# Turning a bf16 adjacency mask by transposing DMAs instead of TensorE and ScalarE, in twenty of 32 graphs of a four-layer graph network

### What is the reference?

```python
def _L0_gnn_ref(h, W, a, adj):
    Wh = h @ W
    e = _leaky((Wh @ a1)[:, :, None] + (Wh @ a2)[:, None, :])
    e = jnp.where(adj > 0, e, -9e15)
    attention = softmax(e, axis=1)
    return _leaky(jnp.einsum('bij,bjf->bif', attention, Wh))
...
h = jnp.maximum(_layernorm(x), 0.0)
x = x + _L0_gnn_ref(h, L0_gnn_W, L0_gnn_a, adj)
h = jnp.maximum(_layernorm(x), 0.0)
x = x + _L1_gnn_ref(h, adj, Wq, Wk, Wv, Wo)     # 8-head attention, softmax over the last axis, mask adj
h = jnp.maximum(_layernorm(x), 0.0)
x = x + _L2_gnn_ref(adj, h, ...)                # two graph attention layers (4 heads, then 1), softmax over axis 1,
                                                # mask (adj > 0) | eye
h = jnp.maximum(_layernorm(x), 0.0)
x = x + _L3_gnn_ref(h, adj, ...)                # one head, softmax over the last axis, mask adj + eye
```

### What does the change do?

For graphs 6 to 25 a new step of SyncE, `mtd`, waits for `masks` and issues two DMAs with transpose=True, one for each 128x256 tile of the mask; they write `mask_t` directly. TensorE's `mt` and ScalarE's `mtE` are left out for those graphs, and `z0` waits for the DMAs' semaphore in place of ScalarE's. The first six and the last six graphs keep the old way. `mtd` stands in the queue's order after `aj` and ahead of `wr2`. The step `dn`, which opens the diagonal of the mask, now waits for all eight score steps of layer 1 by name in place of the last alone. The tables of planned times gain an entry for `mtd` and are otherwise as before.

```diff
@@ -144,7 +144,8 @@
                 ("sc4", 493.91), ("sc5", 494.21), ("sc6", 501.24), ("sc7", 501.24), ("rs2", 513.58), ("nm2", 513.6),
                 ("b2", 540.4), ("sc2_1", 553.37), ("sc2_0", 565.35), ("dn", 578.05), ("sb2b", 587.27),
                 ("rs3", 602.1), ("sb3b", 620.71)),
-            "SP": (("xi", 367.81), ("aj", 408.27), ("wr2", 527.75), ("br2", 528.58), ("store", 644.35)),
+            "SP": (("xi", 367.81), ("aj", 408.27), ("mtd", 449.0), ("wr2", 527.75), ("br2", 528.58),
+                ("store", 644.35)),
         }
         START = (0.0, 38.38, 77.3, 115.92, 154.1, 193.01, 231.45, 270.05, 308.72, 347.24, 385.85, 424.45, 463.05,
             501.6, 540.19, 578.74, 617.34, 655.98, 694.51, 733.07, 771.7, 810.23, 848.84, 887.42, 925.9, 964.69,
...
@@ -280,6 +282,8 @@
             ("tz2b", 29): 4, ("ou3", 29): 3, ("pj3", 30): 15, ("tz2_0", 31): 6, ("tz3b", 30): 5, ("rw4", 31): 33,
            
         }
+
+        BY_PE = (*range(6), *range(G - 6, G))
 
         ONE, TWO = 1, 2
         FILLS = {
@@ -306,6 +310,8 @@
 
         def turns(who):
             for _, g, _, name in sorted((planned(name, g), g, tau[name], name) for name, _ in TIMES[who] for g in range(G)):
+                if name in (("mtd",) if g in BY_PE else ("mt", "mtE")):
+                    continue
                 if g == 0 if name in ONCE else g >= len(SLOTS) or name not in ("xi", "aj"):
                     yield name, g
 
@@ -352,6 +358,7 @@
 
         w0_in, w1_in, w2_in = sem("w0_in"), sem("w1_in"), sem("w2_in")
         qk_in, v_in, o_in, rows_in = sem("qk_in"), sem("v_in"), sem("o_in"), sem("rows_in")
+        mask_turned = sems("mask_turned")
         ident_made = sem("ident_made")
         columns_made = sem("columns_made")
         adj_loaded, x_loaded, stored = sems("adj_loaded"), sems("x_loaded"), sems("stored")
@@ -433,6 +440,11 @@
                     load_adj(g)
                 elif name == "xi":
                     load_x(g)
+                elif name == "mtd":
+                    sp.wait_ge(pool_steps[s], at["masks", g])
+                    for r in range(T):
+                        sp.dma_start(mask_t[s][:, :, r * P:(r + 1) * P], mask_n[s][:, r, :], transpose=True).then_inc(
+                            mask_turned[s], 16)
                 elif name == "wr2":
                     sp.wait_ge(dve_steps[s], at["xv0", g])
                     sp.wait_ge(dve_steps[s], at["xv1", g])
@@ -520,7 +532,8 @@
                     pool.wait_ge(dve_steps[s], at["z0", g])
                     open_diagonal(s, mask_t[s])
                 elif name == "dn":
-                    pool.wait_ge(dve_steps[s], at["z1_7", g])
+                    for h in range(HEADS1):
+                        pool.wait_ge(dve_steps[s], at[f"z1_{h}", g])
                     open_diagonal(s, mask_n[s])
                 elif name == "vs":
                     pool.wait_ge(dve_steps[s], at["ri0", g])
@@ -895,7 +908,11 @@
                         made = v.bn_aggr(mean_var[s][:, t, :], bn[s][:, t, :])
                 elif name in ("z0", "z3"):
                     if name == "z0":
-                        dve.wait_ge(act_steps[s], at["mtE", g])
+                        if g in BY_PE:
+                            dve.wait_ge(act_steps[s], at["mtE", g])
+                        else:
+                            dve.wait_ge(mask_turned[s], 16 * T * len([h for h in range(s, g + 1, len(SLOTS))
+                                                                      if h not in BY_PE]))
                         if g == SLOTS[-1]:
                             dve.wait_ge(columns_made, 3)
                     turned = "rw0" if name == "z0" else "rw3"
```

### What did one profiled run look like?

One profiled execution on the slowest core, in us unless ns is written; L12 is line 12 of the kernel. 1 busy time (PEld: TensorE's weight loads), 2 busy tenths in 40 slices (PEclk: granted clock), 3 DMA queues, 4 the chain that ended last, 5 costly groups with the idle time before them and its releaser, 6 DMA issues.

```text
span 1265.9 us, 26610 instructions
## 1 busy us (share of the span) xinstructions
PE 1234.8 (98%) x8295; PEld 1022.5 (81%) x8295; DVE 996.0 (79%) x4024; ACT 1011.6 (80%) x2785; POOL 914.4 (72%) x1870
## 2 busy tenths in 40 slices
PE   7899999999999999999999999999999999999987
PEld 6677888888888888888888888888888887888775
DVE  3577788787888788888778888888888877888865
ACT  3798787888888888888888888888888887878852
POOL 6677777868778778777777877877877778676641
PEclk9999999999999999999999999999999999999999
DMA  6001111110111110111111011110001120100000
GB/s 212 1 26 35 35 43 43 43 28 17 43 43 43 43 35 18 34 43 43 43 43 24 20 43 43 43 43 26 10 35 43 35 67 10 34 27 19 17 26 34
DMA packets 43580, 47.84 MB, mean 38 GB/s; under 512 B 11184, under 2 KB 38960, under 8 KB 43440
## 3 DMA queue, kind: packets, MB, share of 16 engines
q1 hardware_dynamic: 43440, 46.15, 12.7%
HBM read 37.62 MB, written 8.52 MB: 36 GB/s over the span
## 4 chain that ended last, share of the span: by engine, by line
PE 82%; DVE 7%; ACT 5%; POOL 3%; issue 1%; DMA 1%; DVEq 0%; ACTq 0%; POOLq 0%
PE ps L565 13%; PE ps L577 12%; PE ps L630 8%; PE ps L695 8%; PE ps L686 8%; PE ps L586 7%; PE ps L672 7%; PE ps L643 5%; PE ps L659 4%; PE ps L622 4%; PE ps L608 4%; PE ps L571 2%; DVE z L862 2%; ACT z L797 2%; POOL z L494 1%
## 5 line engine op out<-in xcount | busy, mean ns | idle before, releaser
L494 POOL TENSOR_SCALAR z<-z,rec 128x256 f32<-128x256 f32 x768 | 360.4, 489 | 137.0 <-DVE rec L941 122.1
L797 ACT ACTIVATE z<-z,neg_max 128x256 f32<-128x256 f32 x512 | 253.3, 499 | 32.2 <-DVE neg_max L930 31.8
L565 PE MATMUL ps<-ident,z 128*128 128x128 f32 x1792 | 237.3, 274 | 3.6 <-POOL z L494 2.6
L565 PEld LDWEIGHTS ps<-ident,z 128*128 128x128 f32 x1792 | 205.1, 141 | 26.7 <-POOL z L494 4.3
L930 DVE CUSTOM_DVE_ANT_0 z<-ps,mask_n 128x256 f32<-128x256 f32 x512 | 185.4, 417 | 50.8 <-PE ps L643 46.4
L862 DVE CUSTOM_DVE_ANT_0 z<-pT,mask_t 128x256 f32<-128x256 f32 x256 | 147.3, 632 | 2.6 <-DMA pT<-passing 2.6
L784 ACT ACTIVATE pT<-ps 128x1024 f32<-128x1024 f32 x128 | 129.6, 1017 | 24.5 <-PE ps L659 12.6
L791 ACT ACTIVATE z<-z,neg_max 128x256 f32<-128x256 f32 x256 | 126.4, 498 | 0.7
L586 PE MATMUL ps<-val,pT 128*128 128x259 f32 x512 | 123.1, 384 | 2.9 <-ACT pT L809 2.9
L672 PE MATMUL ps<-w_sb,hT 128*128 128x260 f32 x512 | 123.1, 384 | 1.5 <-ACT hT L746 1.3
L695 PE MATMUL ps<-w_sb,pT 128*128 128x258 f32 x512 | 118.8, 385 | 3.0 <-DVE pT L975 2.8
(11 more groups left out here) (88 smaller groups left out, 2643.4 us busy)
## 6 DMA issues: line engine op xcount, KB each, us to landing
pT<-passing SPq DMA_DIRECT2D x32, 512.0 KB, 4.6
x_in<-in_x SPq DMA_DIRECT2D x32, 256.0 KB, 5.1
qkT<-in_adj SPq DMA_DIRECT2D x32, 256.0 KB, 2.7
out<-x_run SPq DMA_DIRECT2D x32, 256.0 KB, 4.2
w_sb<-in_L_gnn_W SPq DMA_DIRECT2D x3, 256.0 KB, 6.3
w_sb<-in_L_gnn_W SPq DMA_DIRECT2D x1, 512.0 KB, 8.0
passing<-cols SPq DMA_DIRECT2D x32, 4.0 KB, 2.1
pT<-in_L_gnn_a SPq DMA_DIRECT2D x2, 128.0 KB, 5.2
```

The costliest lines, as they stand in the source:

```text
L494: made = op.tensor_scalar(z[s][:, h % 4, t, :], z[s][:, h % 4, t, :], factor(h, t), 0.0, ALU.mult, ALU.add)
L565: done = tr(halves(b)[:, m, t * P:(t + 1) * P], z[s][:, h % 4, t, m * P:(m + 1) * P], ident[:])
L797: made = fn(z[s][:, h % 4, t, :], z[s][:, h % 4, t, :], ACT.Exp, scale=-1.0, bias=neg_max1[s][:, h, t:t + 1], accum_out=sum1[s][:, h, t:t ...
```

### What were the times without the change?

| | |
|---|---|
| median of 3 runs | 1269.2 us (1267.56 to 1269.25) |
| profiled execution | 1267.8 us, span 1265.9 us |
| TensorE busy | 1234.8 us (98%), granted clock 0.998 of full speed |
| VectorE, ScalarE, GpSimd busy | 996.0 (79%), 1011.6 (80%), 914.4 us (72%) |
| chain that ended last | PE 82%, DVE 7%, ACT 5%, POOL 3% |
| DMA | 47.84 MB, mean 38 GB/s |
| ScalarE's copy of the turned mask (line 735) | 32 times, median 592 ns |

### What happened to the run time?

About level: a run takes 0.25% less time than it did.

The changed kernel takes 1265.6 us (median of ten runs, 1262.47 to 1266.63) against 1268.7 us for the kernel before in the same runs (1267.31 to 1270.35): ratio 0.9975, 95% interval 0.9967 to 0.9983. That is 3.1 us faster; 2.2 to 4.2 us by the interval. The forecast was 4.4 us. Executions of one kernel fall in two groups (beside the experiments the kernel before took 1267.0 us, the median of thirteen, at a mean granted clock of 1.000, and 1269.3 us, the median of ten, at 0.998 or 0.999), so the difference of two medians need not match the ratio given with them.

The account below looks back on a forecast made before the run. The prediction took TensorE to bound the middle stretch; removing the mask's transposes gave 1269.2 - 4.4 = 1264.8 us, with ScalarE's relief, the freed bank and the added DMAs counted as nothing. Range 1261 to 1290 us.

Parts of the forecast that it names:

- TensorE sets the pace: Middle stretch: TensorE busy 838.82 of 840 us, other engines 16 to 24% free; only its stream or new waits move the end.
- ScalarE's 0.59 us per graph: Middle graphs: ScalarE loses one eviction of about 0.59 us per graph, counted as nothing because ScalarE has idle time.
- 0.22 us for four bf16 transposes: Middle graphs: the mask's transposes leave TensorE's stream, saving 0.22 us per graph, 4.4 us over twenty graphs.
- the budget: SyncE's queue, middle graphs: 9.6 us from the mask made at 611.03 to VectorE's first read of the turned mask at 620.61.
- 4 to 7: SyncE's queue: estimated us for two transposing DMAs back to back with some issue cost, said to fit the 9.6 us.
- The way to the other side: Middle graphs: DMAs of 6 us each land the mask late, VectorE stands 2.4 us, TensorE starves; about 1313 us; slower 0.29.

### Why was the prediction right, with one term a little large?

**Main cause.** The kernel is 3.1 us faster (ratio 0.9975) because TensorE, the only engine without free time in the middle of the run, no longer turns the mask of twenty graphs. With only those transposes taken out, a copy of the same size left on ScalarE and no transposing DMA at all, the ratio was 0.9979 and each middle graph behind the first three took 37.21 us in place of 37.44, as in the changed kernel. With the transposes left in and only ScalarE's copy replaced by the DMAs, the ratio was 1.0004 and each middle graph took 37.44 us. Compared at equal mean granted clock, taking out TensorE's transposes alone gave 3.6 to 3.7 us (1263.3 against 1267.0 us, 1265.7 against 1269.3 us), and taking out ScalarE's copy alone gave nothing (1267.0 against 1267.0 us).

**What bounds the kernel.** The prediction said that TensorE sets the pace and that ScalarE's 0.59 us per graph counts for nothing. Both hold, by those two runs, and TensorE is still busy for 838.00 of 840 middle us after the change.

**The size of the gain.** The prediction took 0.22 us for four bf16 transposes, read from the start of the mask's transposes to the start of the next ones (0.39 us, the group's own length, would have been too much, since matmuls overlap), times twenty graphs: 4.4 us. In seventeen graphs the saving is 0.23 us each, 3.93 us together. In the first three middle graphs it is nothing (114.10 us after, 114.01 before). This is the term that was mis-sized: seventeen graphs, not twenty. There the order of the work isn't yet periodic and TensorE arrives ahead of results of VectorE and GpSimd, so its freed time turned into waiting: it was busy 0.74 us less in these three graphs and idle 0.83 us more (1.58 in place of 0.75 us). One such wait is new (0.89 us for a PSUM bank, because the plan of banks shifts when a step leaves it), but it isn't the reason: with the old plan of banks kept, that wait was gone, others stood in its place (1.25 us idle in all) and the three graphs still took 114.09 us. The two profiled spans differ by less, 2.9 us (1265.9 and 1263.0). The other 0.9 us are 0.57 us at the start, before anything that was changed, and 0.36 us behind the last middle graph. Neither is the change, as far as one trace of each kernel shows: the start varied from 12.07 to 12.86 us over six traces, and the stretch behind the last middle graph took 312.7 us in the kernel before and 313.1 us both in the kernel after and with only ScalarE's copy replaced, though that last kernel saves nothing on TensorE.

**The DMAs fit the budget.** The prediction gave them 9.6 us and estimated 4 to 7, from rows of plain transfers alone, which was somewhat too much. Measured: the second issued about 1.2 us behind the first and landed 2.3 us later by the median, about 3.6 us from the first issue to the landed mask. The mask waited 5.7 us for its reader in the graph looked at. The 2.3 us for 64 KB stand between the 2.2 us of the plain 4 KB store and the 2.8 us of the plain 256 KB load of the adjacency in the same queue; no run has a plain transfer of 64 KB. The Trainium skill (Advanced Engine Details and Errata, X-Bar Transpose (TRN2)) says that transposing DMAs on trn2 are as fast as regular ones; for the landing the trace agrees as far as these sizes tell, while SyncE's time per issue is longer, 1.24 us against 0.37 us for the plain store.

**The way to the other side.** The prediction named a late mask as the strongest risk: the mask 2.4 us late in every middle graph, and one us of TensorE lost for each us that VectorE stands. The path is real, and its price was too low. When the same DMAs were issued behind the small store, the broadcast and the store of the result, some 8 us behind the finished mask, VectorE stood 76.3 us for them in nineteen graphs, 4.0 us each, and the ratio was 1.0737. The span grew by 92.1 us (1263.0 to 1355.1): 62.4 us of new waits of TensorE and 29.4 us of slower matmuls, since the granted clock fell to 0.50 at eleven of its nineteen pauses. That is 1.2 us for each us that VectorE stood, where the prediction had 1. The waits alone are 0.8; the clock, for which the prediction had no term, made up the rest. VectorE's free time of some 17% took up only the 13.9 us between 76.3 and 62.4: in sixteen of the nineteen graphs TensorE's value projection of layer 1 writes the PSUM bank that the next graph's late score step reads, so it waited for that very step, whatever VectorE had free afterwards. The prediction's 4 to 7 us from the first issue to the landed mask fit this run better than the changed kernel, with 5.8 us in the graph shown (4.60 us for the second DMA alone, where it takes 2.3 us ahead of the large transfers).

### What carries over to other kernels?

Where one engine is gapless, move its work to something that has room, and count the gain as the step from its group's start to the next group's start, times the repetitions that lie in the gapless part only. Work handed to a DMA cost nothing here while it landed before its reader, so put its issue directly behind its producer and ahead of the large transfers of the same queue: here that place in the order was worth 7.6% (ratios 0.9975 and 1.0737). The Trainium skill (DMA: Bandwidth & Descriptors, Rules for kernel authors) gives part of this advice, to issue the DMA early and wait late on its semaphore, and the two runs agree with it.

### What did the runs show of the hardware?

A transposing DMA of a 128x256 bf16 tile, SBUF to SBUF, takes SyncE 1.24 us to issue (1.17 to 1.31) and lands 2.3 us after issue (2.3 to 3.1) where no large transfer is just ahead of it, but 4.1 us by the median and up to 6.4 us behind a 512 KB broadcast and a 256 KB store. Four bf16 128x128 transposes in the gapless stream of TensorE take 0.22 us from their start to the start of the next group, and leaving them out gave 0.23 us per graph.

A 3.77 us pause of TensorE, in a stream that was gapless before, was followed by a stretch at granted clock 0.50: 3.78 us for eight matmuls in place of 1.89. So this pause cost more than its own length. It was not so for every pause: of nineteen pauses of 2.2 to 4.8 us in that run eleven were followed by such a stretch. The same pause can go either way. Near the end of the run TensorE pauses for 2.6 us; the sixteen matmuls behind it take 5.41 us in the kernel after, and 3.73 us in the kernel without the transposing DMAs, whose work there is the same:

```profile
1221.54 5.41 PE L708 MATMUL ps<-w_sb,pT 128*128 128x258 f32 x16 [2.59 <-DVE pT L992]
1221.73 3.73 PE L708 MATMUL ps<-w_sb,pT 128*128 128x258 f32 x16 [2.60 <-DVE pT L992]
```

In five profiled executions (the late issue left aside) the clock fell there in three and not in two. From graph 31's projection to the end they take 119.3 to 119.6 us with the fall and 118.0 to 118.1 us without it, which is at least half of the 2.3 us between 1267.0 us (at a mean granted clock of 1.000) and 1269.3 us (below it) for the kernel before.
